# Attention: q and k transposed once in f32, split afterwards, and spread by DMA

## The diff under test

q and k are scaled to `rows_c`, [component, pair of heads] for each half of the heads, and transposed once in f32: four transposes for each side. DVE then splits the transposed rows (96 partitions x 512) into three bf16 parts in `parts`, and 24 transfers of 48 KB a sequence copy the parts into the slots of `qkT`, issued from SP (for the first sequence the twelve of k from ACT). `turn_qk`, `copy_qk` and the slot layout on DVE are gone. Each half of the projection has its own bank, its copy on ACT is one instruction in place of two, and the projection runs two sequences ahead of the scores in place of one; its first pass is moved into the feed-forward stage before. The forming of the lines is in two pieces, `lines_a` and `lines_b`. The loops over sequences on ACT, DVE and POOL are written out.

```diff
-SLOT_HEADS = [4 * quad + x for quad in range(HEADS // 4) for x in (0, 2, 1, 3)]
+SLOT_HEADS = [4 * (r // 2) + 2 * half + r % 2 for half in range(2) for r in range(PAIRS)]
+SLOT_PARTS = ((0, 0, 0, 1, 1, 2), (2, 0, 1, 0, 1, 0))
+QK_LOADS = 2 * 2 * SLOTS
+HALF_ROWS = PAIRS * COMPS
...
+        def load_qk(e, b, side):
+            for x in range(3):
+                e.wait_ge(s("part_ready"), 6 * b + 3 * side + x + 1)
+                for slot in range(SLOTS):
+                    if SLOT_PARTS[side][slot] == x:
+                        for half in range(2):
+                            first = ROWS_B * half + COMPS * slot
+                            e.dma_start(qkT[b % 2][first:first + COMPS, :, T * side:T * side + T],
+                                        parts[HALF_ROWS * half:HALF_ROWS * (half + 1), side, x, :]).then_inc(s("qk_loaded"), 16)
...
+            for b in range(B):                       # SP
+                if b >= 2:
+                    e.wait_ge(s("scored"), UNITS * (b - 1))
+                load_qk(e, b, 0)
+                if b >= 1:
+                    load_qk(e, b, 1)
...
+            def turn_side(b, side):                  # PE
+                e.wait_ge(s("rows_ready"), b + 1)
+                if side == 0:
+                    e.wait_ge(s("v_copied"), 2 * b + 2)
+                elif inside(b + 1):
+                    e.wait_ge(s("turn_bank_free"), nt + b + 4)
+                for i in range(NT):
+                    n = 2 * (NT * side + i)
+                    ins = e.transpose(bank((7, 5)[side])[0:2 * HALF_ROWS, P * i:P * i + P],
+                                      rows_c[:, n:n + 2, :, :].rearrange("p n c r -> p (n c r)"), ident[:, :])
+                ins.then_inc(s(("q_turned", "k_turned")[side]), 1)
...
             def scores(b, q, u):
-                        if n in (0, 2):
-                            e.wait_ge(s("qk_copied"), PAIRS * b + 4 * g + 2 + n)
+                if u == 0:
+                    e.wait_ge(s("qk_loaded"), 16 * QK_LOADS * (b + 1))
...
                     def body(b, q):                  # PE, one sequence
-                        scores(b, q, 0)
-                        turn_qk(b, q, 2)
-                        scores(b, q, 1)
-                        turn_qk(b, q, 3)
...
+                        scores(b, q, 2)
+                        if not first:
+                            weigh(b - 1, 1 - q, 5)
+                        if inside(b + 1):
+                            value_rows(b + 1, 1 - q)
+                        scores(b, q, 3)
+                        if not first:
+                            turn_pv(b - 1, 1)
+                        scores(b, q, 4)
+                        if inside(b + 2):
+                            turn_z5(b + 2, q)
+                        scores(b, q, 5)
+                        weigh(b, q, 0, 0)
+                        scores(b, q, 6)
+                        if inside(b + 1):
+                            turn_side(b + 1, 0)
+                        weigh(b, q, 0, 1)
+                        scores(b, q, 7)
+                        if inside(b + 1):
+                            turn_side(b + 1, 1)
...
+                        scores(b, q, 11)
+                        if inside(b + 2):
+                            project(b + 2, q, 0, (0,))
...
+                            if u == 3 and inside(b + 1):     # ACT, after exponential u
+                                copy_v(b + 1, 1 - q)
+                            if u in (13, 15) and inside(b + 2):
+                                copy_coord(b + 2, (u - 13) // 2)
+                            if u == 2 and inside(b + 1):
+                                guess_len(b + 1, 1 - q)
+                            if u == 5 and inside(b + 2):
+                                copy_z(b + 2, q)
+                            if u == 8 and b > 0:
+                                copy_att(b - 1)
+                            if u == 11 and inside(b + 3):
+                                ln_norm(e, stage, b + 3, 1 - q)
...
+            def unit_rows(b):                        # DVE
+                e.wait_ge(s("inv_len"), b + 1)
+                lv = line[:, :, :, :].rearrange("p s g c -> p (s g) c").rearrange("p (n r) c -> p n c r", r=PAIRS)
+                scale = inv_len[:, :].rearrange("p (n r) -> p n r", r=PAIRS).unsqueeze(2).to_broadcast([P, 2 * NT * 2, COMPS, PAIRS])
+                e.tensor_tensor(rows_c[:, :, :, :], lv, scale, ALU.mult).then_inc(s("rows_ready"), 1)
+
+            def split(b, side):
+                e.wait_ge(s(("q_turned", "k_turned")[side]), b + 1)
+                if b > 0:
+                    e.wait_ge(s("qk_loaded"), 16 * QK_LOADS * b)
+                src = bank((7, 5)[side])[0:2 * HALF_ROWS, :]
+                hi, mid, lo = (parts[0:2 * HALF_ROWS, side, x, :] for x in range(3))
+                left = rest[0:2 * HALF_ROWS, :]
+                e.tensor_copy(hi, src).then_inc(s("part_ready"), 1)
+                e.drain()
+                e.tensor_tensor(left, src, hi, ALU.subtract).then_inc(s(("q_split", "k_split")[side]), 1)
+                e.drain()
+                e.tensor_copy(mid, left).then_inc(s("part_ready"), 1)
+                e.drain()
+                e.tensor_tensor(lo, left, mid, ALU.subtract).then_inc(s("part_ready"), 1)
...
                     def body(b, q):                  # DVE, one sequence
-                        copy_qk(b, q, 2)
-                        copy_qk(b, q, 3)
...
+                        if inside(b + 1):
+                            lines_b(b + 1)
+                        if b > 0:
+                            norm_att(b - 1, 0)
+                            copy_pv(b - 1, 1)
+                        if b > 0:
+                            norm_att(b - 1, 1)
+                        if inside(b + 1):
+                            unit_rows(b + 1)
+                            split(b + 1, 0)
+                            split(b + 1, 1)
+                        if inside(b + 3):
+                            ln_stats(e, stage, b + 3, 1 - q)
+                        if b > 0:
+                            add_att(b - 1)
+                        copy_pv(b, 0)
+                        if inside(b + 2):
+                            lines_a(b + 2)
```

More of the change, by code:

```diff
@@ L61 @@
 NORM_EPS = 1e-6
-QK_BANK = (7, 5, 7, 5, 7, 7, 7, 7)
 QUANT = 128.0
@@ L178, in program @@
         cursor[0] = 0
+        probs = [part([4, 1024]) for q in range(2)]
+        assert feed_forward_end <= cursor[0]
         qkT = [part([PAIRS, 2 * T], BF16) for q in range(2)]
-        probs = [part([4, 1024]) for q in range(2)]
         coord = part([2, 2 * NT * HEADS, 6])
@@ L184, in program @@
         line = part([2, NT * HEADS, COMPS])
-        rest = part([2, NT * HEADS, COMPS])
+        rows_c = part([2 * NT * 2, COMPS, PAIRS])
+        parts = part([2, 3, T], BF16)
+        rest = part([T])
         len2 = part([2 * NT * HEADS])
@@ L558, in add_bias @@
                         e.tensor_tensor(xv, xv, att_bias[:, :].unsqueeze(1).to_broadcast([P, NT, C]), ALU.add).then_inc(s("x_biased"), 1)
+                    ln_rstd(e, stage, 2, 0)
                     lengths(0, 0)
@@ L562, in _ @@
                     add_bias(0, 0)
+                    add_bias(1, 1)
                     def body(b, q):
[L565 to L568, removed]
+                        if inside(b + 1):
                             lengths(b + 1, 1 - q)
-                        if inside(b + 2, B):
-                            ln_rstd(e, stage, b + 2, q)
-                    pairs(e, body, ahead=True)
+                        if inside(b + 2):
+                            add_bias(b + 2, q)
+                        if inside(b + 3):
+                            ln_rstd(e, stage, b + 3, 1 - q)
+                    pairs(e, body, fixed=True)
                     lead(e, stage, ln_rstd)
@@ new lines, in project @@
+            def project(b, q, half, tiles):
+                if tiles[0] == 2 * half:
+                    if half == 0:
+                        e.wait_ge(s("turn_bank_free"), nt + b + 3)
+                    if b > 0:
+                        e.wait_ge(s(("q_split", "k_split")[half]), b)
+                rows = bank((7, 5)[half]).rearrange("p (v s i f) -> p v s i f", v=2, s=2, i=2)
+                for i in tiles:
+                    dst = rows[:, :, :, i % 2, :]
+                    e.matmul(dst, zT[q][:, 1 + P * i:1 + P * i + P], w_qk[:, :, :].rearrange("p v (s f) -> p v s f", s=2),
+                             start=True, stop=False, skip_group_check=True)
+                    ins = e.matmul(dst[:, :, 0, :], zT[q][:, P * i:P * i + P], w_qp[:, :, :], start=False, stop=True,
+                                   skip_group_check=True)
+                if tiles[-1] == 2 * half + 1:
+                    ins.then_inc(s("coord_bank"), 1)
@@ new lines, in scores @@
+            def scores(b, q, u):
+                g, n = u // 9, u % 9
+                if u == 0:
```

(210 more changed lines are left out.)

202 lines of the change are left out of this document (60 added, 142 removed).

## The computation

```python
q1 = (x_bigram @ W1_q).reshape(B, T, H, 4);  q2 = (x_bigram @ W2_q).reshape(B, T, H, 4)
L_q = exterior(q1, q2)              # six products p1[i]*p2[j] - p1[j]*p2[i], divided by their norm
k1 = (x @ W1_k).reshape(B, T, H, 4); k2 = (x @ W2_k).reshape(B, T, H, 4)
L_k = exterior(k1, k2)
JL_k = L_k @ _J6.T                  # components reversed, with signs
attn = jnp.einsum('bqhc,bkhc->bhqk', L_q, JL_k) * scale
attn = jax.nn.softmax(jnp.where(causal, attn, -jnp.inf), axis=-1)
v = (x @ W_v + b_v).reshape(B, T, H, d_head)
out = jnp.einsum('bhqk,bkhd->bqhd', attn, v).reshape(B, T, D)
return out @ W_o + b_o              # H = 16 heads, d_head = 8
```

## The kernel as it stood

| | before |
|---|---|
| median of 3 runs | 753.85 us |
| profiled execution, its own time | 750.93 us |
| its span | 749.1 us |
| PE busy / PEld busy | 603.1 us (81%) / 409.4 us (55%) |
| DVE busy | 545.9 us (73%) |
| ACT busy | 406.1 us (54%) |
| POOL busy | 228.8 us (31%) |
| exponentials of attention (L1232) | 144 from 177.1 to 422.4 us |

### Profiler output for the unedited kernel

The page is one execution under the profiler, slowest core; times in us unless marked ns, Lnnn a source line. Parts: engine busy times, 40 slices in busy tenths (PEclk is TensorE's granted clock), DMA queues, the critical chain, the costliest instruction groups (busy, mean ns, idle before and its releaser), DMA issues.

```text
span 749.1 us, 17696 instructions
## 1 busy us (share of the span) xinstructions
PE 603.1 (81%) x6668; PEld 409.4 (55%) x6668; DVE 545.9 (73%) x1414; ACT 406.1 (54%) x739; POOL 228.8 (31%) x300
## 2 busy tenths in 40 slices
PE   1889964536898989989898767888777899999775
PEld 1677753424464655646544357677555465565554
DVE  7998947754757658576574577899889677666695
ACT  4598848312777677777775672222276222222474
POOL 7255665120102011021000131677555312111253
PEclk9999995785999999999999977999999999999999
DMA  8401135000000000000000000000000000000012
GB/s 319 94 2 31 32 101 211 0 1 0 2 3 2 2 3 3 2 2 2 3 2 2 1 1 0 1 0 0 2 1 0 0 1 1 0 0 1 0 43 70
DMA packets 26127, 17.64 MB, mean 24 GB/s; under 512 B 18626, under 2 KB 24260, under 8 KB 25668
## 3 DMA queue, kind: packets, MB, share of 16 engines
q1 hardware_dynamic: 26052, 16.61, 7.2%
HBM read 12.41 MB, written 2.10 MB: 19 GB/s over the span
## 4 chain that ended last, share of the span: by engine, by line
PE 36%; DVE 20%; issue 20%; ACT 13%; DVEq 6%; POOLq 2%; POOL 1%; DMA 1%; ACTq 0%
ACT z L385 4%; PE ps L869 4%; PE ps L1071 3%; PE ps L1066 3%; PE ps L816 3%; ACT shared L1137 3%; DVE shared L1731 2%; DVEq L348 2%; PE ps L1057 2%; PE ps L1058 2%; PE ps L848 2%; DVE shared L1736 2%; POOLq L369 1%; PE ps L841 1%; DVE st L347 1%
## 5 line engine op out<-in xcount | busy, mean ns | idle before, releaser
L1232 ACT ACTIVATE shared<-ps 128x1024 f32<-128x1024 f32 x144 | 143.5, 1030 | 55.4 <-PE ps L848 54.2
L366 POOL TENSOR_TENSOR rstd<-arg,minus_half 128x4 f32<-128x4 f32 (+1 forms) x56 | 63.8, 1139 | 219.7 <-DVE arg L354 133.8
L385 ACT ACTIVATE z<-x_tile,shift,rstd 128x128 f32<-128x128 f32 (+1 forms) x192 | 78.3, 483 | 39.6 <-POOL shift L370 39.5
L1624 DVE COPY shared<-ps 100x1024 bf16<-100x1024 bf16 x64 | 44.2, 691 | 55.9 <-PE ps L816 55.9
L869 PE MATMUL ps<-shared 128*32 128x512 f32 (+7 forms) x1024 | 80.0, 421 | 0.0
L816 PE MATMUL ps<-ident_b,shared 128*100 128x128 bf16 x512 | 43.5, 232 | 23.3 <-DVE shared L1620 18.9
L848 PE MATMUL ps<-shared 36*64 36x448 bf16 (+7 forms) x1024 | 56.5, 288 | 0.0
L816 PEld LDWEIGHTS ps<-ident_b,shared 128*100 128x100 bf16 x512 | 34.9, 132 | 35.6 <-DVE shared L1620 20.2
L545 POOL TENSOR_TENSOR shared<-shared 128x128 f32<-128x128 f32 x8 | 3.2, 401 | 164.1 <-ACT shared L1245 164.1
L347 DVE BATCH_NORM_STATS2 st<-x_tile 128x6 f32<-128x128 f32 (+1 forms) x224 | 48.3, 278 | 0.1
L498 POOL TENSOR_TENSOR shared<-shared 128x512 f32<-128x512 f32 x32 | 35.5, 1110 | 41.1 <-ACT shared L1128 41.1
(11 more groups left out here) (192 smaller groups left out, 1426.1 us busy)
## 6 DMA issues: line engine op xcount, KB each, us to landing
shared<-in_zeros SPq DMA_DIRECT2D x2, 2048.0 KB, 10.1
shared<-in_x_blocks SPq DMA_DIRECT2D x4, 512.0 KB, 6.8
x_tile<-in_x SPq DMA_DIRECT2D x1, 2048.0 KB, 11.1
shared<-shared SPq DMA_DIRECT2D x16, 128.0 KB, 2.7
out_x<-x_tile SPq DMA_DIRECT2D x8, 256.0 KB, 2.3
late<-in_dft_f SPq DMA_DIRECT2D x1, 768.0 KB, 4.6
shared<-in_w_lin SPq DMA_DIRECT2D x1, 512.0 KB, 7.4
late<-in_dft_i SPq DMA_DIRECT2D x1, 512.0 KB, 5.3
```

What stands on the lines that cost most here:

```text
L366: ins = e.tensor_tensor(rstd[q][:, 0:k, :], arg[q][:, 0:k, :], minus_half[:, 0:k * NT].rearrange("p (k i) -> p k i", k=k), ALU.pow)
L385: ins = e.activation(z[q][:, i, :], x_tile[:, tile(seq(stage, b), i)], ACT.Identity, bias=shift[q][:, i:i + 1], scale=rstd[q][:, 0, i:i + 1])
L1232: e.activation(dst, src, ACT.Exp, scale=SCALE).then_inc(s("p_ready"), 1)
L1624: e.tensor_copy(qkT[q][0:QK_ROWS, r, :], bank(QK_BANK[r]).bitcast(BF16)[0:QK_ROWS, :]).then_inc(s("qk_copied"), 1)
```

## Expected

The prediction took PE to bound the attention stage, busy 28.2 of about 30.6 us a sequence. From 753.9 us it took 34 for eight sequences, added 4 for transfers and took 3 for the start: 721 us, range 704 to 744.

## Measured

Slower: a run takes 3.7% more time than it did.

| | before | after |
|---|---|---|
| median | 753.97 us (4 runs) | 779.85 us (4 runs, 776.45 to 783.97) |
| ratio, 95% interval | | 1.0366 [1.0324, 1.0409] |
| span of the profiled execution | 749.1 us | 776.3 us |
| first exponential of attention starts | 177.1 us | 188.5 us |
| last exponential ends | 422.4 us | 448.5 us |

The span is 27.2 us longer. The exponentials start 11.4 us later, the stretch from the first to the last is 14.7 us longer (260.0 in place of 245.3 us), and what follows is 1.1 us longer. Those 14.7 us are 2.9 us more for each of the six sequences in the middle, on the mean, less 0.9 us at the first and 2.1 us at the last.

A forecast was written before the change was run, and what follows sets the result against it.

The forecast's parts named there:

- SP issues a transfer of this kind every 0.45 to 0.5 us, so 11 to 12 us: Attention stage, SP's queue: issuing the 24 new transfers of a sequence was to take 11 to 12 us, plus a few to land.
- the 11 us that the prediction gave the first part: Attention stage: the first split part was to be ready about 11 us into a sequence, so transfers finish at about 25 us.
- the 26.4 of the forecast: Forecast length of one attention sequence: 25.4 us on PE plus about 1 us given back, 4.2 us less than before.
- Just in time, I charge 4 us in all: Attention stage: transfers finish just in time, perhaps one us late in some sequences; 4 us charged for the whole kernel.
- the ring: Mid-sequence, 24 slow transfers and their wait circle with the transposition: 33 us instead of 26, kernel about 772 us; chance 0.08.
- Removed from TensorE: 3.4 us of transpositions and 1.8 us of waits a sequence.: PE in attention: f32 transposes replacing bf16 ones save net 3.4 us, vanished waits for DVE's split and copies 1.8 us.
- the 1 us given back: Attention sequence: about 1 us added because ACT is close behind PE and they exchange only two pairs of banks.
- the 34 us forecast: Attention stage: total gain from eight sequences, each 4.2 us shorter, before transfer charges and the start of the stage.
- The start of the stage: forecast 3 us earlier: Start of attention: projection and first half of line products come earlier, but 24 transfers are exposed; 3 us gained.
- DVE loses its copies and most of the split and is no bound.: DVE in attention, busy 21.2 us a sequence before: it was to lose work and not limit the sequence.

## Review

### Why the prediction was wrong

**The main cause.** The change replaces copies on VectorE by 24 transfers a sequence from one queue, and a transfer costs its queue 0.765 us, with 24 KB as with 48 KB. That is 18.35 us of issues behind a first part that is ready only 13.5 us into the sequence, and 2.2 us of landing: a ring of 34.0 us, where the sequence took 30.8 us before. TensorE stood still for 3.7 to 6.6 us in each of seven sequences; in one looked at closely it stood for 4.0 us and then had a granted clock of 0.52 for the next 4.9 us. With half as many transfers, and the same work on TensorE, VectorE and ScalarE, a sequence took 28.8 us and the kernel 741.7 us in place of 779.9, although two zero fills on GpSimd, 3.5 us each, stood ahead of the stage. With half the bytes in all 24, and the same fills, it stayed at 779.4 us, with 2 us less from the first exponential to the last; with all 24 transfers but six of them issued from ScalarE's queue the kernel took 747.1 us, faster than before by 0.7% (interval 0.3 to 1.1%). The Trainium skill, "DMA: Bandwidth & Descriptors", section "Rules for kernel authors", says that spreading transfers over queues brings no bandwidth and only saves issue time; the issue time was the bound here, and on that these runs agree; on bandwidth no run here bears.

**The step that failed: "SP issues a transfer of this kind every 0.45 to 0.5 us, so 11 to 12 us".** They took 18.35 us. Right mechanism, wrong row. I took the 0.43 us of a load of a small parameter array from HBM. The new transfers go from SBUF to SBUF, and the kernel before already had sixteen of those in its first stage, with these issue times in ns (smallest, median, largest) and 2.7 us to land in the median:

```profile
L455 SPq DMA_DIRECT2D shared<-shared x16: 585/692/1996, 20.4 to 82.3; - x16
```

Twenty-four of the median are 16.6 us. With the 11 us that the prediction gave the first part, the transfers would have been seen to end at about 30.3 us: 4 us past the 26.4 of the forecast, and about level with the old sequence. The 11 us were too short as well: the first part was ready 13.5 us into a sequence, and 12.0 us with twelve transfers, where the clock stayed up. "Just in time, I charge 4 us in all" became 41.5 us of waits.

The prediction named the ring as its strongest way to the other side and priced it at 33 us a sequence and 772 us in all, close to the 34.0 and 779.9 measured, but gave it a chance of 0.08. That closeness is in part luck: at its own price of about 1 us for each issue, 24 issues behind 11 us already make 35 us before anything lands.

**Removed from TensorE: 3.4 us of transpositions and 1.8 us of waits a sequence.** The first nearly held: with twelve transfers TensorE was busy 25.4 us against 28.5 in a whole sequence before, 3.1 us less, at a clock of 1.00 in both. The second did not, nor did the 1 us given back suffice: the new order has waits of its own, for VectorE's copy of the weighted values (10.6 us in all) and ScalarE's copy of the output (10.3 us), and without the ring a sequence took 28.8 us and not 26.4. Even so, with twelve transfers the stretch from the first exponential to the last was 21.3 us shorter than before (224.0 in place of 245.3), of the 34 us forecast; about 2 us of that lie in each of the six middle sequences and the rest in the first and the last.

**The lower clock was not in the sum.** I counted waits at their own length. TensorE was busy 27.5 us a sequence behind the ring and 25.4 us without it for the same products: a wait of 4 us at the end of each sequence cost 2.1 us more of TensorE's time. About 1.5 us of it I put into the ring, since from the first scores to the next split it is 12.7 us with 24 transfers and 11.2 with twelve; that is read from the two traces and not taken apart by a run.

**The start of the stage: forecast 3 us earlier, measured 11.4 us later.** This is a second miss, of 14 us. The first projection did come into the stage before. But the way from the start of the first scaled product to the first exponential took 20.5 us in place of 11.3. (That product started at 165.8 us before and at 168.0 after, behind statistics and reciprocal roots of a later sequence; but three more runs with the same program up to there started it at 163.6, 165.6 and 167.3 us, so these 2.2 us are within the scatter. In those three the way took 20.1 to 20.7 us.) Twelve of the first transfers were issued by ScalarE in 10.26 us, beginning only at 175.05. With half the transfers the way from the product to TensorE's first scores took 14.7 us in place of 19.7, so about 5 us of the 9.2 are issues; the rest was read from the traces and not taken apart by a run.

**"DVE loses its copies and most of the split and is no bound."** By busy time that is so (17.7 us of 34.0). But the scaled product stands in the ring ahead of the transposition and grew from 0.96 to 2.52 us. Reading the lines in the order in which they lie, it took 2.02 us, because POOL's addition ran beside it in seven of eight sequences, and 0.96 us in the one without; total time did not move (779.6 us), as the ring got only 0.2 us shorter.

### What to carry to other kernels

When copies are turned into transfers, count the transfers and price the issue by a row of the same kind (SBUF to SBUF, similar shape), then write the ring down: when is the first one ready, plus count times issue, plus landing, against the length of a pass. If it is close, cut the count or use a second queue of an engine whose later work nobody waits for; with twelve of the issues on POOL the kernel took 790.0 us, more than the 779.9 of one queue, since other engines waited for what stood behind the issues. Count a wait on TensorE at more than its own length where the clock falls behind it: here 4 us of standing cost 2.1 us more of busy time.

### What was not expected of the hardware

- Issuing a transfer of 48 rows cost the same for 24 KB and for 48 KB: 18.36 and 18.35 us for 24 of them on SP. On ACT's queue an issue took 0.74 us in the median, and ACT's exponentials ran on beside it; on POOL twelve took 6.88 us, 0.57 each.
- A product of two SBUF operands on DVE (128 x 768) took 0.96 us alone and 2.02 us beside an addition on POOL; with a read in steps of six elements 1.54 and 2.52 us. The first such product of the kernel before, which also ran beside POOL's addition, took 1.93 us. The Trainium skill, "SBUF — State Buffer", section "Who interferes with whom", says that a DVE instruction with two SBUF inputs contends with a GpSimd instruction that reads SBUF; the runs agree, with about 1 us for each meeting.
- After 4.0 us without work on PE the granted clock over the next 4.9 us of full work was 0.52, and a pass of sixteen f32 products in it took 1.93 us where a pass of the same shape 16.5 us earlier took 1.07.
